# Self attention of a fused eight-stage kernel: gate logits and two tiles' keys between the turns, the second half's queries inside the loop, keys a tile ahead, and group sums moved to later places

## The diff under test

- TensorE: the logits of tiles 0 to 3 and tile 0's keys and values come before the turn of the second half, which follows them; then the logits of tiles 4 to 7, tile 1's keys and values, and the queries of the first half. The queries of the second half move to t = 1 of the loop, and keys and values of tile t+1 (no longer t) are made at t. Scores of tile 0 wait for the first half's queries alone, those of tile 4 for the second's.
- ScalarE: two of the six casts of ternary weights stay ahead of the loop, the others come one by one at t = 2 to 5; the queries' copies follow TensorE's order.
- VectorE: the group sums 0 and 1 come after tile 1's `select`; 2 and 3 at t = 11, after the variance of the last four tiles; 4 and 5, with the scales' arithmetic, at t = 2 of the cross attention.

```diff
@@ pe_attention
-            if s == 0:
-                token_to_channel(XN, 0, s_xn, NT)
             def gate_logits(hf):
+                e.wait_ge(s_turned, TURN["att0"] + KC * (hf + 1))
+                if hf == 0:
+                    e.wait_ge(x_done, NT)
             def key_value(i):
                 if i >= 2:
                     e.wait_ge(s_att["kv_selected"], i - 1)
-                if i == 0:
-                    e.wait_ge(s_turned, TURN["att0"] + KC)
-                    e.wait_ge(x_done, NT)
             def scores(i):
                 if s == 0:
-                    if i == 0:
-                        e.wait_ge(s_att["q_ready"], 4)
+                    if i in (0, 4):
+                        e.wait_ge(s_att["q_ready"], 2 + 2 * (i // 4))
             if s == 0:
+                e.wait_ge(s_xn, NT + 4)
+                turn_half(XN, 0, 0)
+                gate_logits(0)
                 key_value(0)
-                gate_logits(0)
-                for hf in range(2):
-                    e.wait_ge(s_turned, TURN["att0"] + KC * (hf + 1))
-                    if hf == 1:
-                        gate_logits(1)
-                    project_half(wqkvT, 0, XT, hf, KC * hf, s_att["q_in_psum"])
+                e.wait_ge(s_xn, 2 * NT)
+                turn_half(XN, 1, KC)
+                gate_logits(1)
+                key_value(1)
+                project_half(wqkvT, 0, XT, 0, 0, s_att["q_in_psum"])
...
-                if s == 0 and 1 <= t < NT:
-                    key_value(t)
+                if s == 0 and t == 1:
+                    project_half(wqkvT, 0, XT, 1, KC, s_att["q_in_psum"])
+                if s == 0 and 1 <= t < NT - 1:
+                    key_value(t + 1)
@@ act_attention
             if s == 0:
-                for c in range(TW // TCH):
-                    if c == 4:
-                        leave_half(QT, 0, 0, s_att["q_in_psum"], s_att["q_ready"])
+                for c in range(2):
                     act_ternary_cast(e, c)
-                    if c == 1:
-                        gate_exponents()
-                leave_half(QT, 1, KC, s_att["q_in_psum"], s_att["q_ready"])
+                gate_exponents()
+                leave_half(QT, 0, 0, s_att["q_in_psum"], s_att["q_ready"])
...
+                if s == 0 and t == 1:
+                    leave_half(QT, 1, KC, s_att["q_in_psum"], s_att["q_ready"])
+                if s == 0 and 2 <= t < TW // TCH:
+                    act_ternary_cast(e, t)
@@ vec_attention
-                if s == 0 and t == 0:
-                    for c in range(TW // TCH):
+                if s == 0 and t == 1:
+                    for c in range(2):
                         vec_ternary_sums(e, ch, c)
...
                     norm_variance(e, ch, 2, 4, NT, first=NT - 1)
+                    for c in range(2, 4):
+                        vec_ternary_sums(e, ch, c)
+                if s == 1 and t == 2:
+                    for c in range(4, TW // TCH):
+                        vec_ternary_sums(e, ch, c)
```

## The program it belongs to

```python
x = x + _L0_xattn_ref(...)                      # wkv scan
x = x + _L0_ffn_ref(_layernorm(x), W_gate, W_qkv)
x = x + _L1_xattn_ref(_layernorm(x), ctx, ...)  # int8 cross attention
...
def _L0_ffn_ref(x, W_gate, W_qkv):
    gating = jax.nn.softmax(x @ W_gate.T, axis=-1)
    idx = jnp.argmax(gating, axis=-1)
    indicator = jax.nn.one_hot(idx, H)
    top1_val = jnp.max(gating, axis=-1, keepdims=True)
    qkv = x @ W_qkv.T
    q, k, v = jnp.split(qkv, 3, axis=-1)
    k_shared = jnp.einsum('bth,bthd->btd', indicator, k)
    v_shared = jnp.einsum('bth,bthd->btd', indicator * top1_val, v)
    att = jnp.einsum('bhqd,bkd->bhqk', q, k_shared) / sqrt(hd)
    att = softmax(where(causal, att, -inf))
    return jnp.einsum('bhqk,bkd->bhqd', att, v_shared)

def ternary_quant(w_fp32, g=64):                # layer 6's weights
    w_g = w_fp32.astype(bf16).reshape(-1, g)
    scale = jnp.clip(jnp.mean(jnp.abs(w_g), axis=-1, keepdims=True), 1e-08, None)
```

## The kernel as it stood

| | |
|---|---|
| median of 3 runs | 794.25 us (792.49 to 796.47) |
| the profiled execution | 794.42 us, span 792.6 us |
| mean granted TensorE clock of it | 0.899 |
| busy over the whole span | PE 638.2 us (81%), DVE 490.2 (62%), ACT 314.7 (40%), POOL 241.4 (30%) |

### Its profile

How to read it: one execution, slowest core, us unless ns; L and a number is a source line. 1 busy time by engine, 2 the same in 40 slices (tenths; PEclk the granted TensorE clock), 3 DMA queues, 4 the chain that set the end, 5 groups by cost and what they waited for, 6 DMA issues and landing times.

```text
span 792.6 us, 11112 instructions
## 1 busy us (share of the span) xinstructions
PE 638.2 (81%) x3798; PEld 399.0 (50%) x3799; DVE 490.2 (62%) x1022; ACT 314.7 (40%) x534; POOL 241.4 (30%) x247
## 2 busy tenths in 40 slices
PE   1651879986973299999786998887999999999990
PEld 1241525544662135556444666554666666666660
DVE  6998588875988899898666777963222222222223
ACT  4910423324567038887653666502111111111110
POOL 3312055547821199740322312002111111111100
PEclk9675879998996559999987999979999999999996
DMA  7000402010004434651306004970000000000005
GB/s 266 0 0 15 158 0 68 14 54 1 1 1 98 107 91 104 183 152 60 103 7 279 1 1 168 412 310 27 24 24 27 26 26 26 26 22 25 20 15 172
DMA packets 32318, 61.72 MB, mean 78 GB/s; under 512 B 6232, under 2 KB 26712, under 8 KB 29944
## 3 DMA queue, kind: packets, MB, share of 16 engines
q1 hardware_dynamic: 24480, 48.93, 19.3%
q10 hardware_dynamic: 5632, 6.29, 2.2%
q0 software_dynamic: 2160, 5.90, 2.2%
HBM read 47.22 MB, written 13.50 MB: 77 GB/s over the span
## 4 chain that ended last, share of the span: by engine, by line
PE 54%; DVE 32%; issue 6%; POOL 3%; ACT 3%; DMA 2%; SPq 0%; DVEq 0%; POOLq 0%; ACTq 0%
PE bank L1907 18%; PE bank L1928 8%; PE bank L1485 4%; DVE region L1213 3%; PE bank L1126 2%; PE bank L1086 2%; PE bank L1918 2%; DVE XN L366 2%; PE bank L542 2%; PE bank L1110 2%; PE bank L570 2%; PE bank L1505 2%; PE bank L506 2%; DVE region L2217 2%; POOL rstd L380 1%
## 5 line engine op out<-in xcount | busy, mean ns | idle before, releaser
L1907 PE MATMUL bank<-region,wide 128*128 x368 | 142.3, 540 | 1.6 <-issue 1.6
L1786 DVE TENSOR_TENSOR wide<-wide,bank 128x448 f32<-128x448 f32 x46 | 28.5, 621 | 120.0 <-ACT wide L1834 120.0
L1907 PEld LDWEIGHTS bank<-region,wide 128*128 128x128 f32 x368 | 68.1, 190 | 61.7 <-issue 61.5
L1213 DVE TENSOR_REDUCE region<-bank 128x2 f32<-128x512 f32 x128 | 80.1, 680 | 6.9 <-PE bank L1086 6.3
L1684 POOL DMA_INDIRECT choice_results<-wide,to_row x23 | 22.7, 987 | 182.9 <-DVE wide L1799 182.9
L1928 PE MATMUL bank<-region,XN 128*128 x322 | 73.4, 379 | 1.2 <-DVE wide L1799 1.2
L1149 ACT ACTIVATE region<-bank 128x1024 f32<-128x1024 f32 x64 | 62.9, 1024 | 15.6 <-PE bank L1110 15.5
L1834 ACT ACTIVATE wide<-bank 128x448 f32<-128x448 f32 x46 | 24.9, 543 | 106.2 <-PE bank L1907 106.2
L1928 PEld LDWEIGHTS bank<-region,XN 128*128 128x128 f32 x322 | 59.5, 190 | 9.3 <-issue 2.2
L1086 PE MATMUL bank<-region 128*128 128x256 bf16 x256 | 51.9, 304 | 8.8 <-DVE region L1213 6.0
L380 POOL TENSOR_TENSOR rstd<-vareps,half_neg 128x4 f32<-128x4 f32 x16 | 18.3, 1146 | 122.0 <-DVE vareps L376 122.0
(11 more groups left out here) (309 smaller groups left out, 1236.0 us busy)
## 6 DMA issues: line engine op xcount, KB each, us to landing
region<-in_L_ffn_experts_dram SPq DMA_DIRECT2D x8, 2688.0 KB, 15.9
region<-ctx_parts SPq DMA_DIRECT2D x24, 192.0 KB
region<-norm_parts SPq DMA_DIRECT2D x24, 192.0 KB
channel_values<-wide ACTq DMA_DIRECT2D x8, 512.0 KB, 3.8
ctx_parts<-region SPq DMA_DIRECT2D x40, 64.0 KB, 2.0
region<-in_L_ffn_w_gate_up_dram SPq DMA_DIRECT2D x4, 512.0 KB, 6.1
wide<-channel_values SPq DMA_DIRECT2D x16, 128.0 KB, 2.5
norm_parts<-region SPq DMA_DIRECT2D x24, 64.0 KB, 3.6
```

What stands on the lines that cost most here:

```text
L1213: e.tensor_reduce(nmax[i % 2][:, at_:at_ + KC], score_bank("scores", n).rearrange("p (c n) -> p c n", c=KC), AX.X, ALU.max, negate=True).t ...
L1786: e.tensor_tensor(HB8[par][:, cols], silu8[:, cols], bank[hf][:, 512:512 + I8 // 2], ALU.mult)\
L1907: last = e.matmul(bank[hf][:, 512 * gu:512 * gu + hw], xbT[par][:, P * c:P * c + P], region[:, bass.ds(off + (2 * gu + c) * I8 + hw * hf, ...
```

## Forecast, written ahead of the run

Up to the loop one chain (turn, logits, gates, select) sets the time, then TensorE bounds tile 0 and has no slack from tile 2. Terms 6.3 + 1.7 + 1.0 = 9.0 us: 794.25 to 785.2 us, range 782.3 to 788.8.

## Measured

The edit hardly moved the run time (-0.49%).

The changed kernel takes 789.78 us (median of 6 runs, 788.19 to 790.83) where the kernel before takes 793.69 us (6 runs beside it). The ratio is 0.9951 with a 95% interval of 0.9934 to 0.9968: 3.9 us faster, less than half of the 9.0 us forecast and above the top of the forecast range. The profiled execution took 790.83 us, its span is 789.0 us, its mean granted TensorE clock 0.911.

A forecast was written before the change was run, and what follows sets the result against it.

The forecast's parts named there:

- First logits and tile 0's keys run in TensorE's idle time at half clock and end at 83.4 us; gates 6.3 us earlier.: Before the loop: both start near 77.6 us, the second turn slips about 2.5 us, gates start near 87.1 instead of 93.44.
- From the gates to tile 0's shift 14 us, as before.: Loop start: TensorE bounds tile 0 with keys, queries, a key transpose and scores; shift near 101 instead of 107.48 us.
- From tile 0's to tile 2's shift 1.7 us less.: Early loop: two periods of keys, scores and transposes at full clock take about 11.8 instead of 13.5 us.
- One key product fewer in the loop, about 1 us.: Loop from tile 2 on: 1.8 us less TensorE work, of which nearly as busy VectorE lets perhaps 1 through.
- The moved sums fit into VectorE's idle time.: Later places: two sums (2.4 us) fit in 2.83 us idle, two with scales' arithmetic (3.7 us) in 4.30 us.
- What lies behind shifts along.: Stages after the loop: they move earlier with the lead; no separate gain or loss was entered in the sum.

The follow-up runs named there:

- the two kernels filled at all places: Changed kernel and kernel before, each with spare matrix products in TensorE's waits in both front and cross attention: 785.59 and 791.42 us.
- the 34: Changed kernel with 34 spare products ahead of the first turn, 3 behind each turn, 24 and 5 in the cross attention: 785.59 us; kernel before also got 34: 791.42 us.

## Afterwards

### Why the prediction was wrong

**The main cause.** The change was forecast to save 9.0 us and saved 3.9. By the two traces, TensorE's granted clock took most of the rest: the first logits ran wholly at half clock (3.60 us, where some 2.2 were forecast), the clock fell to half again behind them (1.8 us), and 2.6 us of lead were lost in the cross attention, the stage behind, whose work hardly changed. Runs with spare matrix products, whose outcome nothing uses and which kept the clock up, bear this out. With them in all these places the changed kernel reached the gates (where VectorE starts on the logits) at 85.35 us instead of 89.09, and tile 0's shift (where VectorE starts on tile 0's scores) at 98.03 instead of 103.86. With them in the cross attention alone, the whole kernel took 787.5 us instead of 789.8, and the stage 57.6 us instead of 61.3. With them in both kernels, the change was worth 5.8 us by the medians and 7.0 by the ratios to the kernel before. So 2 to 3 of the missing 5 us are shown for the whole kernel; the rest is read from traces, in part because the clock of the filled kernels fell at other places.

**Which part made the gain.** TensorE's order alone, with all six group sums left behind tile 0's select, measured 789.4 us, the same as the full change (789.8), in part by luck: the clock cost the two kernels different amounts at two places behind, 1.4 us more for the order alone at tile 7's shift and 2.9 us less in the cross attention. The sums' move alone measured 792.2 us against 793.4 beside it. The two do not add up, as each removes the same wait: in the kernel before VectorE was in 6.84 us of sums while TensorE waited for tile 1's select. With the gates earlier and more of TensorE's own work ahead of the scores, that time is free anyway.

Step by step, as the forecast put it:

1. *First logits and tile 0's keys run in TensorE's idle time at half clock and end at 83.4 us; gates 6.3 us earlier.* Right in kind, mis-sized. The gates came 4.35 us earlier. They were priced at 5.8 us together, which leaves 2.2 for the logits beside 3.6 for the keys; the logits took 3.60 us and the keys as much again, and both ended at 85.0 us. In the kernel before the first logits had taken 2.15 us, but there the clock rose from half to full while they ran (timeline and windows of the kernel before):

```profile
86.03 2.15 PE L495 MATMUL bank<-region 128*128 128x16 f32 x16
```

```profile
86.00:86.60 0.60, 0.60 (x5) 0.57 (x3) 0.00 (x0) 0.00 (x0) 0.00 (x0) 0.50 1.06 420
86.60:88.20 1.60, 1.60 (x15) 1.60 (x15) 0.00 (x0) 0.00 (x0) 0.00 (x0) 0.99 0.92 374
```

Wholly at half clock they were to be priced at twice their full-clock time of 1.85 us. The heavy DMA traffic of these stretches is not the reason: from 85.0 to 89.4 us the DMA share was 0.83 and the changed kernel's second logits took 1.96 us. The remaining 0.4 us of the miss lie between the end of the keys and the gates (4.1 us instead of 3.7).
2. *From the gates to tile 0's shift 14 us, as before.* It was 14.8 us. The forecast took full clock from there on. The clock fell to 0.50 at 89.4 us, after TensorE had idled 0.69 us and run logits of 16 columns each, and stayed there to 92.7 us: tile 1's key product took 3.31 us instead of 1.88 and the queries 3.99 instead of 3.60. That is 1.8 us. With spare products the stretch took 12.7 us, so the structure was faster than forecast, and that 14 came so near 14.8 is in part luck: two errors of opposite sign.
3. *From tile 0's to tile 2's shift 1.7 us less.* Right: 11.63 instead of 13.48 us, 1.85 less. More than half of it is the clock, which here worked for the change: in the kernel before it stood at 0.50 from 103.7 to 114.0 us, and a key product took 3.62 us instead of 1.88. With spare products in both kernels the stretch took 12.31 and 11.64 us, only 0.7 apart.
4. *One key product fewer in the loop, about 1 us.* Mis-sized: 0.6 us from tile 2's shift to tile 7's. From tile 5's to tile 7's shift the changed kernel took 12.6 us, the one before 13.0. VectorE became the bound at 6.3 us a tile. Where TensorE could have gone on, tile 7's key waited for its select, as the timeline of the changed kernel shows:

```profile
143.66 0.23 DVE L764 TENSOR_SCALAR region<-region 128x16 f32<-128x16 f32 x1
...
144.02 0.29 POOL L448 COPY region<-region 128x128 f32<-128x128 f32 x1 [1.94 <-issue]
...
144.36 0.33 PE L514 MATMUL bank<-ident,region 128*128 128x128 f32 x1 [1.30 <-POOL region L448]
```

5. *The moved sums fit into VectorE's idle time.* Right. Two ended 0.59 us, and two with the scales' arithmetic 0.27 us, before their engine had other work. In the cross attention they cost nothing: with spare products the stage took 57.6 us with them (changed kernel) and 57.6 us without (kernel before), and in two kernels without spare products in that stage 58.5 us with them and 58.4 without.
6. *What lies behind shifts along.* This step failed, and it cost the most: it put at nothing what the clock does in the stage behind. 6.1 us of lead entered the cross attention, 3.5 left it. The clock rose later in its first part (tile 2's scores 3.08 us instead of 2.10) and fell once near its end (from 222.5 to 225.9 us, 1.6 us lost on the same instructions). The same work took 58.7 us before the change and 61.3 after it.

The account by the two traces: 9.0 forecast, less 1.95 at the gates, less 0.7 from there to tile 0's shift, plus 0.15, less 0.4 for the key product, less 2.6 in the cross attention, gives 3.5; the spans differ by 3.6, the medians by 3.9.

"TensorE: Matmul & The Clock Gate" of the Trainium skill ("What's actually happening") says that the engine starts at the slow level after idling, and that how many products run slow varies from run to run of one kernel with the phase at which the hardware looks. These traces agree in that the rise is not tied to where the work begins: in the kernel before TensorE began again at 80.85 us, after 3.87 us of idle time, and had the full clock at 86.6 us; in the changed one it worked from 73.80 us on with no idle time over 0.7 us, and had it only at 86.0 us. They are single executions of two kernels, so they do not show the variation from run to run.

What stays open: whether the clock's fall near the end of the cross attention is bound to the change or to the place where an execution's work happens to lie. The traces of the changed kernel and of the sums moved alone both have it (61.3 and 61.4 us), both with sums in that stage; but the changed kernel with only its front filled has the same sums and took 58.5 us. One profile of each is too few to tell how often it comes. The same holds for every stage time above: the other executions of the kernel before had mean granted clocks of up to 0.914, where its profiled one had 0.899.

### What to carry to other kernels

Work moved into an engine's idle time ahead of a busy stretch is to be priced at the granted clock of that very stretch, which the windows view gives, and a lead gained there is not carried through later stages one for one: look for each place where TensorE restarts after a wait, since a restart at half clock took 1.0 us back here, and a fall near the stage's end 1.6 us. Where two edits remove the same wait, price them together and not one after the other: here the order alone brought all of it. And if a front is bound by half-clock work, spare products in the wait before it may be worth a try. With 22 and 3 of them in the front the kernel took 5.5 us less, but in its trace only 1.6 us of the lead had arisen by the start of the cross attention; with 24 and 5 in the cross attention it took 2.3 us less. They have to last until the real work starts: the 22 ended 2.8 us early and the clock fell again, the 34 did not. And look at the later stages again, as the clock there can change too.

### What the runs showed of the hardware

- TensorE's clock fell to 0.50 with the engine almost never idle: 0.69 us of idle time and 16-column logits preceded the fall at 89.4 us. The same fall is in all three profiles with this order and nothing in the gap (near 88.0, 89.4 and 89.9 us); in both that had three 512-column products in it the clock stayed at 1.00.
- At 0.50 sixteen-column products slow down as the wide ones do: the sixteen logits take 3.60 us against 1.85 to 1.96 at 1.00. "TensorE: Matmul & The Clock Gate" of the Trainium skill ("Wait — 56ns, not 53.3ns?") gives the spacing of back-to-back products as the columns over 1.2 or, to within 2.5 ns, 2.4 GHz. The spare bf16 products of 512 columns agree (0.43 us apart at 0.50, 0.22 us at 1.00); the fp32 ones of the key product lie twice as far apart (0.86 and 0.43 us), with the same factor of two between the levels.
- Filling TensorE's waits did not hold the clock everywhere: in the two kernels filled at all places it stood at 0.50 from 536.3 to 543.1 us and from 533.3 to 540.2 us, where the changed kernel unfilled had 1.00. Their runs spread over 6 us, as did those with the front alone filled; the changed kernel unfilled spread over 2.6 us, but the kernel before, unfilled, over 7.3 us (791.2 to 798.5), so the spread is not shown to come from the filling.
